# Slot arithmetic between the two query products, two statistics moved, and quotient transposes in transpose mode

### What does this kernel compute?

```python
x = x + attn(layernorm(x)); x = x + moe(layernorm(x))
# attn: 8 heads of 16; q, k rotated
num = einsum(q, kv) * scale + vsum;  den = einsum(q, ksum) * scale + 512
o = (num / den + conv5(v, lepe_w) + lepe_b) * (h @ Wg.T);  return o @ Wo.T
# moe: E = 8, top 2 of softmax(h @ gate_w.T)
out += (silu(h @ w1[e] + b1[e]) @ w2[e] + b2[e]) * comb_w[..., e]
```

### Which lines change?

The transposes of the quotient are issued in transpose mode. `place(i - 4)` moves from behind `q_s` to between `q_c` and `q_s`. Two layer statistics move ahead of the product that makes the probabilities, and the statistics handed out later in the chain move on by two.

```diff
@@ TensorE, step
                     for j in range(SUB):
                         last = nc.tensor.matmul(CV[:, j * P:(j + 1) * P], att[:, j, :], idn, start=False, stop=True,
-                                                skip_group_check=True)
+                                                is_transpose=True, skip_group_check=True)
                     last.then_inc(s["a_tr"], 1)
@@ VectorE, choose_first
                 link(nc.vector.reciprocal(red[:, w], red[:, w]), 5)
                 low_tokens(i, 1 - par)
-                link(nc.vector.tensor_tensor(pr[:, w], ex[:, w], bc(red, n), ALU.mult), 6)
-                pick(link, pr[:, w], oh[:, 0, w], 7, n)
+                if i < NB:
+                    statistic(i, par, 6)
+                    statistic(i, par, 7)
+                link(nc.vector.tensor_tensor(pr[:, w], ex[:, w], bc(red, n), ALU.mult), 8)
+                pick(link, pr[:, w], oh[:, 0, w], 9, n)
@@ VectorE, choose_second
-                link(nc.vector.scalar_tensor_tensor(pr2[:, w], oh[:, 0, w], -2.0, pr[:, w], ALU.mult, ALU.add), 12)
-                pick(link, pr2[:, w], oh[:, 1, w], 13, n)
+                link(nc.vector.scalar_tensor_tensor(pr2[:, w], oh[:, 0, w], -2.0, pr[:, w], ALU.mult, ALU.add), 14)
+                pick(link, pr2[:, w], oh[:, 1, w], 15, n)
@@ VectorE, step
                     nc.vector.tensor_tensor(q_c[:], qp[:, 0:512], cosT, ALU.mult)
+                    if on(i, 4):
+                        place(i - 4)
                     if has_ln(i - 1):
                         shifts(i)
                     after(dve, "qp_psum", b + 1)
                     nc.vector.tensor_tensor(q_s[:], qp[:, 512:1024], sinT, ALU.mult).then_inc(s["q_sin"], 1)
                 if has_ln(i - 1) and not on(i, 0):
                     shifts(i)
-                if on(i, 4):
+                if on(i, 4) and not on(i, 0):
                     place(i - 4)
                 if on(i, 2):
                     residual(d)
```

### What did one profiled run look like?

One profiled execution on the slowest core, in us unless ns is written; L12 is line 12 of the kernel. 1 busy time (PEld: TensorE's weight loads), 2 busy tenths in 40 slices (PEclk: granted clock), 3 DMA queues, 4 the chain that ended last, 5 costly groups with the idle time before them and its releaser, 6 DMA issues.

```text
span 577.1 us, 10537 instructions
## 1 busy us (share of the span) xinstructions
PE 515.5 (89%) x2917; PEld 420.5 (73%) x2917; DVE 459.8 (80%) x1402; ACT 304.1 (53%) x667; POOL 367.9 (64%) x318
## 2 busy tenths in 40 slices
PE   2999899999999997997687989999999998999990
PEld 1787688877787776775566767878878786878870
DVE  6667978999999997876586768887878897878881
ACT  2434434444333332422574766777767776767770
POOL 3333257777777776667625500488878887888773
PEclk9999969999999998989597999999999999999995
DMA  8624985885888851004534777798888999999944
GB/s 283 180 74 136 356 303 195 290 293 198 290 290 291 288 197 41 29 31 169 186 124 167 275 260 256 282 284 277 268 289 293 291 298 310 310 307 284 327 158 124
DMA packets 65322, 134.22 MB, mean 233 GB/s; under 512 B 8176, under 2 KB 24944, under 8 KB 60272
## 3 DMA queue, kind: packets, MB, share of 16 engines
q1 hardware_dynamic: 51696, 116.23, 56.9%
q0 software_dynamic: 13568, 17.32, 12.5%
HBM read 29.83 MB, written 62.54 MB: 160 GB/s over the span
## 4 chain that ended last, share of the span: by engine, by line
PE 33%; POOL 23%; DVE 15%; issue 13%; DMA 7%; ACT 4%; POOLq 2%; SPq 2%; DVEq 0%; ACTq 0%
POOL rows_in L868 9%; DMA wst<-wres 4%; POOL xres L925 3%; POOL yrow L916 3%; POOL rs L876 3%; PE qp L480 3%; DVE tmp L1066 3%; PE qp L482 3%; PE qp L481 2%; PE kvp L480 2%; PE kvp L481 2%; PE kvp L482 2%; POOL first_got L921 2%; POOL ktok L889 2%; POOLq L909 2%
## 5 line engine op out<-in xcount | busy, mean ns | idle before, releaser
L868 POOL DMA_INDIRECT rows_in<-yrow,slots x128 | 126.1, 985 | 61.9 <-issue 32.6
L1344 DVE TENSOR_TENSOR hl<-hf,hh 128x512 fp32r<-128x512 f32 x156 | 108.5, 695 | 10.3 <-ACT hh L838 5.2
L834 ACT ACTIVATE hf<-qp,wst 128x512 f32<-128x512 f32 x104 | 72.0, 692 | 46.7 <-PE qp L482 42.6
L925 POOL DMA_INDIRECT xres<-rows_out,slots x48 | 79.4, 1654 | 14.6 <-issue 14.3
L1342 DVE CAST hh<-hf 128x512 fp32r<-128x512 f32 x148 | 65.5, 443 | 27.5 <-ACT hf L834 27.1
L916 POOL DMA_INDIRECT yrow<-rows_out,slots x40 | 43.2, 1081 | 51.5 <-issue 51.5
L733 ACT ACTIVATE yrow<-xres,nb,rs 128x128 f32<-128x128 f32 x64 | 26.4, 482 | 54.8 <-DVE nb L1078 54.8
L876 POOL TENSOR_TENSOR rs<-ve,half 128x8 f32<-128x8 f32 x20 | 35.9, 1794 | 23.3 <-DVE ve L980 23.0
L834 ACT ACTIVATE hf<-kvp,wst 128x512 f32<-128x512 f32 x52 | 36.0, 693 | 25.9 <-PE kvp L482 24.5
L480 PE MATMUL qp<-xT_h,wst 128*128 128x512 f32 x104 | 46.2, 444 | 3.3 <-DVE xT_l L1302 1.8
L821 ACT ACTIVATE yo<-gate_wo,wv 128x128 f32<-128x128 f32 x156 | 44.3, 373 | 1.1 <-PE gate_wo L475 1.1
(11 more groups left out here) (219 smaller groups left out, 1472.3 us busy)
## 6 DMA issues: line engine op xcount, KB each, us to landing
wst<-wres SPq DMA_DIRECT2D x39, 1030.5 KB, 5.1
rows_out<-tail SPq DMA_DIRECT2D x28, 1280.0 KB
xg<-rows_in SPq DMA_DIRECT2D x39, 272.0 KB, 3.4
rows_out<-yo SPq DMA_DIRECT2D x39, 256.0 KB, 2.8
wraw<-in_w_experts SPq DMA_DIRECT2D x8, 512.0 KB, 4.2
out_x<-xres SPq DMA_DIRECT2D x16, 256.0 KB
rows_in<-tail SPq DMA_DIRECT2D x9, 272.0 KB, 2.4
rows_in<-yrow,slots POOLq DMA_INDIRECT x128, 3.7
```

The lines of the kernel that those rows point to most:

```text
L834: nc.scalar.activation(hf[n % N_H][:], hbank(t, c), ACT.Silu, bias=b_part(wst[t % NBUF], c, 1)).then_inc(s["h_silu"], 1)
L868: nc.gpsimd.indirect_dma_start(rows_in, bass.IndirectOffsetOnAxis(ap=slots[:, f, k, j:j + 1], axis=0), rows_of(f)[:, j, :], None).then_inc ...
L925: nc.gpsimd.indirect_dma_start(xres[:, b * SUB + j, :], None, rows_out, bass.IndirectOffsetOnAxis(ap=slots[:, b, 0, j:j + 1], axis=0), com ...
L1344: nc.vector.tensor_tensor(hl[n % N_H][:], hf[n % N_H][:], hh[n % N_H][:].bitcast(F32), ALU.subtract).then_inc(s["h_low"], 1)
```

### How long did it take before?

| what | us |
|---|---|
| median of 3 runs | 574.91 (574.31 to 578.15) |
| the profiled execution's own time | 578.92 |
| its span | 577.1 |
| TensorE (PE) busy | 515.5 (89%) |
| VectorE (DVE) busy | 459.8 (80%) |
| GpSimd (POOL) busy | 367.9 (64%) |
| ScalarE (ACT) busy | 304.1 (53%) |
| mean granted TensorE clock, share of full speed | 0.947 |

### What did the forecast say?

TensorE was taken to bound the steady attention steps; 0.2 us saved in each of 12 full steps (2.4 us) plus some 0.6 us in the few before, expert phase unchanged, gave 571.8 us, range 568.5 to 575.5.

### What happened to the run time?

Change in run time: +3.8%.

The changed kernel takes 599.37 us, the median of 10 runs (593.54 to 601.42), against 576.42 us (572.65 to 579.45, 10 runs) for the kernel before. The ratio is 1.0383, with a 95% interval of 1.0339 to 1.0428: slower by about 23 us, where 571.8 us was predicted.

The account below looks back on a forecast made before the run.

Parts of the forecast that it names:

- The step that failed: VectorE before the convolution: `k_c`, `k_s`, the shift and `oT` run through to about 142.7, leaving 0.2 us a step.
- The strongest rival named: Product in `place` meets GpSimd's power for the spreads; `q_s` slips 0.6 us more a step, about 578 us; no separate chance.
- The slip of `q_s`: Gap before the numerator product: `place` waits for the rank products, `q_s` starts later, TensorE's gap grows by 0.2 us.
- The transposes: Quotient's transposes on TensorE, 0.97 us, go to transpose mode: about 0.6 us of work given up a step, 0.2 kept.
- The first five steps: The few steps before the 12 full ones, which have no `place`: some 0.6 us saved in all.
- VectorE's saved time: Stretches at the product in `place` and the probabilities vanish or are filled: about 1.4 and 0.5 us of VectorE a step.

### Why was the prediction wrong?

The measured time is 599.37 us, ratio 1.0383 (1.0339 to 1.0428); 571.8 us was predicted, with a range of 568.5 to 575.5.

**The main cause.** `place` computes the slots, the row numbers to which GpSimd's scatters write; moved ahead of `q_s`, it makes them ready earlier. GpSimd used to pause 1.33 us in each step until they were there; without the pause its sum `ktok`, which adds the two halves of the keys' rotation, starts 1.2 us sooner after the end of the queries' sum `qrot` (4.95 instead of 6.14 us) and meets VectorE's subtraction `lg`, the shift of the gate's logits, which reads two operands from SBUF. That subtraction took 0.19 us and now takes 1.77, ending 0.06 us after `ktok`. `oT` is next on VectorE, and TensorE waits 1.5 us for it ahead of each convolution: the step grows from 15.34 to 16.92 us at a granted clock of 1.00 in both. With `place` moved alone the kernel took 593.92 us and `lg` 1.70 us on average; with `place` put back in the changed kernel it took 578.68 us. With the whole change kept and `ktok` merely made to wait for `lg`, the subtraction fell back to 0.19 us, the steps at full clock to 15.35 us, and the four runs took 575 to 588 us, median 586.03. That median is still some 10 us above the kernel before: five steps of its profiled execution ran at a granted clock of 0.90, which is a second cost, taken up below.

**The step that failed.** The prediction let the two products of the keys' rotation, the logits' shift and `oT` run through undisturbed on VectorE ("`k_c`, `k_s`, the shift and `oT` run through to about 142.7"), so that the convolution could start 0.2 us earlier in each step. It saw that two VectorE operations were stretched by GpSimd's sums and counted their release as gain. It did not ask what else GpSimd's sums would meet once GpSimd itself ran earlier, although the row with its 1.33 us pause for the slots was in the trace, and although `lg` took 1.28 and 0.81 us in the kernel's first two steps that have it, both times ending with `ktok`. The shift was taken at its undisturbed 0.19 us; it took 1.77, and TensorE stood idle 1.5 us ahead of each convolution instead of starting it 0.2 us earlier.

The GPSIMD Engine Reference of the Trainium skill, in Specifications, says that GpSimd's SBUF interfaces are shared with VectorE and that instructions with two SBUF inputs contend. The trace agrees: `lg`, 0.19 us alone, took 1.77 beside `ktok`.

**The strongest rival named** was a collision of the product in `place` with GpSimd's power for the spreads (the reciprocal square roots of the variances), at 0.6 us a step and about 578 us. The kind of event was right and the place wrong: the power had ended at 140.16 when the product started at 140.78, that product took 0.22 us, and `lg` was hit instead, at 1.58 us a step. By the prediction's own terms 12 steps of 0.6 us on top of 571.8 make about 579 us, not 578.

**The slip of `q_s`**, the second product of the queries' rotation, forecast at 0.2 us a step from the wait for the ranks, was sized right: TensorE's gap went from 0.67 to 0.91 us, and with the collision removed and only `place` moved a full-clock step took 15.6 us. What the forecast lacked is that kernels with this slip may lose TensorE's clock: with `ktok` waiting, five steps in the profiled execution had a granted clock of 0.90 and took about 1.5 us more each, with the whole change and with `place` moved alone (four runs of 580 to 590 us). In the profiled execution of the changed kernel itself the seven steady steps had 1.00, so this isn't the cause of their growth.

**The transposes** were to give up 0.6 us a step and leave 0.2. They gave up 0.45, and nothing was left: in transpose mode alone the kernel took 577.81 us, ratio 1.0017 (0.9981 to 1.0053), and the step stayed at 15.34 us. `oT` became the bound ahead of the convolution, and 0.31 us went into waiting for it. The 0.15 us that was kept up to there, where 0.2 was forecast, went into a convolution that took 0.14 us longer from its start to the next step's query products. The first five steps, mostly without `place`, were to save 0.6 us together; in the profiled executions they fell by 1.6 us with the whole change and by 0.7 us with the transpose mode alone.

**VectorE's saved time**, about 1.5 us at the product in `place` and 0.5 at the probabilities (0.69 to 0.17 us), is real and was worth nothing. With `place` moved and the collision removed its product took 0.23 us, and a full-clock step still took 15.6 us. The transpose mode and the moved statistics together took 578.68 us, ratio 1.0036 (0.9991 to 1.008), and the steady step 15.35 us; the moved statistics were not run alone.

**What stays open.** With the same gap of 0.91 us before the numerator product, steps had a clock of 1.00 in the changed kernel and 0.90 in five steps of the one with the wait on GpSimd. No run separates what takes the clock down there. Nor is it shown whether the transpose mode and the statistics add to the loss: 1.0297 (1.0225 to 1.0369) with `place` moved alone and 1.0383 (1.0339 to 1.0428) with all three overlap, and the steady step was 16.92 us in both.

### What carries over to other kernels?

When work is moved so that a helper engine gets its input sooner, list what that engine does next and which instructions it will then run beside; an engine's pause for data can be what keeps two operations apart. If the trace shows a small VectorE operation stretched until a GpSimd sum ends, treat every VectorE operation with two SBUF inputs near that sum as one that can be held, and look first at those that a TensorE wait stands behind. A cut in TensorE's work right in front of a wait is worth only the slack to the next releaser; here that was 0.15 of 0.46 us, and the slower convolution behind the wait took it.

### What did the runs show of the hardware?

- The subtraction `lg` is held although it starts 0.43 us before `ktok` does in the records (148.06 and 148.49), while a scatter is on record (147.52 to 148.47). A scatter alone does not hold it: in the kernel before it took 0.19 us at 141.92 during a scatter from 141.45 to 142.40. Nor does the last scatter ahead of `ktok`: with the whole change and `ktok` made to wait, `lg` took 0.19 us at 196.43 during the scatter from 195.88 to 196.84. So the hold comes with `ktok`, released and next in line; why it begins 0.43 us before the recorded start was not tried.
- The hold lasts to the end of `ktok`, whatever `lg` itself would need: 1.77 us when it started 0.43 us ahead of it, 0.62 us when it started 0.72 us into it (with `oT` ahead of `lg`), each time ending 0.06 us after `ktok`.
- `xnT_l`, an operation of 128x512 elements with one operand in PSUM, ran in its usual 0.69 us at 143.76 beside `ktok` (143.70 to 145.00). `lg` has both operands in SBUF; that this is the difference fits these rows, but no run swapped an operand's place.
- The transpose mode did not lower TensorE's clock: with 0.5 us of such transposes in a 15.3 us step it was 1.00 in the steady steps, as before.
- Within one execution, steps with the same order of work ran in 15.35 us at a clock of 1.00 and in 16.5 to 17.1 us at 0.90 (the whole change with `ktok` made to wait). In one of the latter the clock was at 1.2 GHz for about 3.5 us (126.9 to 130.4), while the products behind the gap before the numerator (ended at 125.00) were running.
